# A graph-attention layer in which the first norm, and a quarter of the attention probabilities, are transposed by way of DRAM and VectorE

### Which function is being tuned?

```python
nx = _ln(x, ln1_g, ln1_b)
q, k, v = nx @ wq + bq, nx @ wk + bk, nx @ wv + bv            # 8 heads of 32 each
bias = jnp.where(adj > 0, 0.1 * adj * adj, -jnp.inf)[:, None]
attn = jax.nn.softmax(jnp.einsum('bhqd,bhkd->bhqk', q, k) / np.sqrt(HD) + bias, axis=-1)
out = jnp.einsum('bhqk,bhkd->bhqd', attn, v)                  # heads put side by side
x1 = x + (out @ wo + bo)
n2 = _ln(x1, ln2_g, ln2_b)
return x1 + gelu(n2 @ w1 + b1) @ w2 + b2                      # w1: 256 x 1024, w2: 1024 x 256
```

### What was edited?

The first norm from unit 5 on is scaled by GpSimd in two operations, written to DRAM by one transfer, read back by four transfers with its 32x32 blocks rearranged (in runs of 32 elements, 128 bytes), and each block is turned by VectorE (`nx_blocks`). From slot 4 on, the first four heads of the first graph of a unit go the same way, by way of `prob_dram`, and into `sneg`, which is free by then. TensorE makes the other 12 of 16 transposes of the probabilities. The products with the values now wait once for both graphs.

```diff
 # sync engine, one slot (before: load_x, load_adj, load_x_res, store of y, each behind its wait)
+            def move_blocks(g):
+                sp.wait_ge(p_nx, g - 4 * UNIT)
+                sp.dma_start(nx_dram.rearrange("(j p) d -> p j d", p=P), nx[:, :, :]).then_inc(dma_zo, 16)
+            def take_blocks(g):
+                sp.wait_ge(dma_zo, 2 * (g - 4 * UNIT))
+                for b in range(4):
+                    sp.dma_start(nx_z[32 * b:32 * b + 32, :, :, :],
+                                 nx_dram.rearrange("(a t) (k b d) -> b t k a d", t=32, b=4, d=32)[b]).then_inc(dma_z, 16)
+            def move_probs(g):
+                sp.wait_ge(p_prob, g + QUARTER)
+                sp.dma_start(prob_dram, prob[:, 0, 0:4, :].rearrange("p h t -> p (h t)")).then_inc(dma_po, 16)
+            def take_probs(g):
+                sp.wait_ge(dma_po, 2 * (g - 3 * UNIT))
+                for b in range(4):
+                    sp.dma_start(sneg[32 * b:32 * b + 32, 0, 0:4, :].rearrange("p h (a t) -> p h a t", t=32),
+                                 prob_dram.rearrange("(a q) (h b t) -> b q h a t", q=32, b=4, t=32)[b]).then_inc(dma_p, 16)
             def slot(g, par, has):
+                    move_blocks(g + 2 * UNIT)
+                    load_x(g + 4 * UNIT, par)
+                    take_blocks(g + 2 * UNIT)
                     load_adj(g + 2 * UNIT)
+                    move_probs(g)
                     load_x_res(g + UNIT, 1 - par)
+                    take_probs(g)
                     sp.dma_start(rows(outs, g - 3 * UNIT), y[1 - par][:, :, :]).then_inc(dma_out[1 - par], 16)
 # GpSimd
+            def ln1_apply(g, par):
+                pool.wait_ge(p_rs1, g + UNIT)
+                wait(pool, d_nxF, g - 5 * UNIT)
+                pool.tensor_tensor(nx[:, :, :], x_in[par][:, :, :], mv1[:, :, 0:1].to_broadcast([P, GG, D]),
+                                   ALU.subtract).then_inc(p_xm, UNIT)
+                pool.wait_ge(p_xm, g - 4 * UNIT)
+                pool.tensor_tensor(nx[:, :, :], nx[:, :, :], rs1[:, :].unsqueeze(2).to_broadcast([P, GG, D]),
+                                   ALU.mult).then_inc(p_nx, UNIT)
             def slot(g, par, has):
+                    pool.wait_ge(d_hlo, g - 3 * UNIT + 6)
+                    ln1_apply(g + 2 * UNIT, par)
                     scale_prob(g, 0)
                     scale_prob(g, 1)
 # TensorE
                     pe.wait_ge(d_v, (ahead if has(1) else g) + UNIT)
-                    prob_transpose(g, 0, 0)
-                    prob_transpose(g, 0, 1)
+                    prob_transpose_second(g)
                     prob_transpose(g, 1, 0)
                     prob_transpose(g, 1, 1)
-                if has(2):
-                    nx_transpose(g + 2 * UNIT)
 # ScalarE
-                    nxT_high(g + 2 * UNIT)
+                    nxF_high(g + 2 * UNIT)
 # VectorE
+            def nx_blocks(g):
+                dve.wait_ge(dma_z, 8 * (g - 4 * UNIT))
+                dve.transpose(nxT[:, :, :].rearrange("p k t -> p (k t)"), nx_z[:, :, :, :].rearrange("p k a d -> p (k a d)")).then_inc(d_nxF, UNIT)
+            def probT_blocks(g):
+                dve.wait_ge(dma_p, 8 * (g - 3 * UNIT))
+                dve.transpose(probT[:, 0, 0:4, :].rearrange("p h q -> p (h q)"),
+                              sneg[:, 0, 0:4, :].rearrange("p h t -> p (h t)")).then_inc(d_probT, QUARTER)
             def slot(g, par, has):
-                    ln1_apply(g + 2 * UNIT, par)
 ...
                     h_low(two_ago, 0)
+                    nx_blocks(g + 2 * UNIT)
-                    probT_out(g, 0, 0)
                     probT_out(g, 0, 1)
                     probT_out(g, 1, 0)
                     probT_out(g, 1, 1)
+                    probT_blocks(g)
                     h_high(two_ago, 1)
```

More of the change, by code:

```diff
@@ L83, in gnn_layer @@
         nx = sb("nx", [P, GG, D])
+        nx_z = sb("nx_z", [P, DC, GG * 4, 32])
+        prob_dram = nc.dram_tensor("prob_dram", [P, 4 * P], F32, kind="Internal").ap()
+        nx_dram = nc.dram_tensor("nx_dram", [T, D], F32, kind="Internal").ap()
         sb("phase_nxT", [P, 16])
@@ L115, in gnn_layer @@
         y = [sb(f"y{i}", [P, GG, D]) for i in range(2)]
+        nxT = sb("nxT", [P, DC, T])
         dense = sb("dense", [P, 512], F32R)
@@ L138, in gnn_layer @@
         d_st1, d_mv1, p_ve1, p_rs1, d_nx = sem("d_st1"), sem("d_mv1"), sem("p_ve1"), sem("p_rs1"), sem("d_nx")
+        dma_po, dma_p = sem("dma_po"), sem("dma_p")
+        dma_zo, dma_z, p_xm, p_nx, d_nxF = sem("dma_zo"), sem("dma_z"), sem("p_xm"), sem("p_nx"), sem("d_nxF")
         s_nxT, a_nxT, d_nxT = sem("s_nxT"), sem("a_nxT"), sem("d_nxT")
@@ L216, in _, with early @@
             load_x_res(UNIT, 1)
-            def slot(g, par, has):
+            def move_blocks(g):
+                sp.wait_ge(p_nx, g - 4 * UNIT)
+                sp.sem_inc(sp_alone, 1)
+                sp.dma_start(nx_dram.rearrange("(j p) d -> p j d", p=P), nx[:, :, :]).then_inc(dma_zo, 16)
+            def take_blocks(g):
+                sp.wait_ge(dma_zo, 2 * (g - 4 * UNIT))
+                sp.sem_inc(sp_alone, 1)
+                for b in range(4):
[3 more added lines that the diff above has]
+                sp.wait_ge(p_prob, g + QUARTER)
+                sp.sem_inc(sp_alone, 1)
+                sp.dma_start(prob_dram, prob[:, 0, 0:4, :].rearrange("p h t -> p (h t)")).then_inc(dma_po, 16)
+            def take_probs(g):
+                sp.wait_ge(dma_po, 2 * (g - 3 * UNIT))
+                sp.sem_inc(sp_alone, 1)
+                for b in range(4):
+                    sp.dma_start(sneg[32 * b:32 * b + 32, 0, 0:4, :].rearrange("p h (a t) -> p h a t", t=32),
+                                 prob_dram.rearrange("(a q) (h b t) -> b q h a t", q=32, b=4, t=32)[b]).then_inc(dma_p, 16)
+            def slot(g, par, has):
+                if has(2):
+                    move_blocks(g + 2 * UNIT)
+                if has(4) and has(2):
+                    load_x(g + 4 * UNIT, par)
+                if has(2):
+                    take_blocks(g + 2 * UNIT)
+                if has(1) and has(2):
+                    sp.wait_ge(d_bias, g + 2 * UNIT)
+                    sp.sem_inc(sp_alone, 1)
+                    load_adj(g + 2 * UNIT)
+                if has(0):
+                    move_probs(g)
+                if has(-1) and has(1):
+                    sp.wait_ge(d_x1, g)
+                    sp.sem_inc(sp_alone, 1)
+                    load_x_res(g + UNIT, 1 - par)
+                if has(0):
+                    take_probs(g)
+                if has(-3):
+                    sp.wait_ge(d_y, g - 2 * UNIT)
+                    sp.sem_inc(sp_alone, 1)
+                    sp.dma_start(rows(outs, g - 3 * UNIT), y[1 - par][:, :, :]).then_inc(dma_out[1 - par], 16)
+            def early(g, par, has):
                 if has(4) and has(2):
@@ L222, in slot, with rest @@
                     load_x(g + 4 * UNIT, par)
+                rest(g, par, has)
+            def rest(g, par, has):
                 if has(1) and has(2):
@@ L234, in slot @@
                     sp.dma_start(rows(outs, g - 3 * UNIT), y[1 - par][:, :, :]).then_inc(dma_out[1 - par], 16)
-            for s in range(-1, FIRST):
-                slot(UNIT * s, s % 2, lambda k: s + k >= 0)
+            for s in range(-1, FIRST - 1):
+                early(UNIT * s, s % 2, lambda k: s + k >= 0)
+            move_blocks(UNIT * (FIRST + 1))
+            load_x(UNIT * (FIRST + 3), 1)
+            take_blocks(UNIT * (FIRST + 1))
+            rest(UNIT * (FIRST - 1), 1, lambda k: True)
             pipeline(sp, slot)
@@ L313, in prologue @@
                 rstd1(5 * UNIT)
+                pool.wait_ge(s_nxT, 5 * UNIT)
+                ln1_apply(5 * UNIT, 1)
                 rstd2(1 * UNIT)
@@ L377, in prob_transpose, with prob_transpose_second, weigh_values @@
                 mm.then_inc(s_probT, QUARTER)
-            def weigh_values(g, par):
+            def prob_transpose_second(g):
+                j, half = 0, 1
+                pe.wait_ge(p_prob, g + HALF)
+                for i in range(4):
+                    mm = nc.tensor.transpose(att[:, 2 * j + half, i * P:(i + 1) * P], prob[:, j, 4 * half + i, :],
+                                             ident[:, :])
+                mm.then_inc(s_probT, HALF)
+            def weigh_values(g, par, together=False):
                 pe.wait_ge(d_v, g + UNIT)
                 for j in range(GG):
-                    pe.wait_ge(d_probT, g + HALF * (j + 1))
+                    pe.wait_ge(d_probT, g + (UNIT if together else HALF * (j + 1)))
                     for hh in range(NH):
@@ L447, in slot @@
                         pe.wait_ge(d_x1, before)
-                    weigh_values(before, 1 - par)
+                    weigh_values(before, 1 - par, True)
                 if has(-2):
@@ L602, in prologue @@
                 pe.wait_ge(a_h, 12)
-                nx_transpose(5 * UNIT)
```

(18 more changed lines are left out.)

### What did one profiled run look like?

The page is one execution under the profiler, slowest core; times in us unless marked ns, Lnnn a source line. Parts: engine busy times, 40 slices in busy tenths (PEclk is TensorE's granted clock), DMA queues, the critical chain, the costliest instruction groups (busy, mean ns, idle before and its releaser), DMA issues.

```text
span 719.9 us, 22087 instructions
## 1 busy us (share of the span) xinstructions
PE 711.4 (99%) x7500; PEld 693.1 (96%) x7500; DVE 608.0 (84%) x2162; ACT 488.2 (68%) x1575; POOL 284.0 (39%) x328
## 2 busy tenths in 40 slices
PE   8999999999999999999999999999999999999997
PEld 7889999999999999999999999999999999999997
DVE  6999888798887888878799787988878899877874
ACT  4887757777566767657776567766657776667731
POOL 2363444423444333444323444233444324444410
PEclk9999999999999999999999999999999999999999
DMA  9110111111111100111101111110111101110000
GB/s 290 41 38 25 53 52 54 51 26 43 33 51 51 51 23 28 51 51 51 51 22 32 48 51 51 40 33 29 51 51 51 36 27 40 37 38 31 17 15 31
DMA packets 37539, 33.23 MB, mean 46 GB/s; under 512 B 2304, under 2 KB 37120, under 8 KB 37504
## 3 DMA queue, kind: packets, MB, share of 16 engines
q1 hardware_dynamic: 36416, 31.74, 14.2%
q10 hardware_dynamic: 1088, 1.05, 0.4%
HBM read 24.39 MB, written 8.39 MB: 46 GB/s over the span
## 4 chain that ended last, share of the span: by engine, by line
PE 94%; DVE 3%; issue 1%; POOL 1%; DMA 1%; ACT 0%; SPq 0%; DVEq 0%; POOLq 0%; ACTq 0%
PE step L164 30%; PE mlp L169 24%; PE att L375 7%; PE mix L169 6%; PE mix L164 6%; PE att L169 6%; PE att L366 5%; PE mix L386 4%; PE step L402 3%; PE step L340 2%; DVE sneg L810 1%; DMA cols_in<-in_vec_cols_dram 1%; POOL prob L278 0%; DVE st L764 0%; DVE nx L775 0%
## 5 line engine op out<-in xcount | busy, mean ns | idle before, releaser
L278 POOL TENSOR_TENSOR prob<-prob,rinv 128x512 f32<-128x512 f32 x128 | 130.6, 1042 | 370.7 <-DVE rinv L817 370.6
L662 ACT ACTIVATE prob<-sneg,mneg 128x128 f32<-128x128 f32 x512 | 198.3, 390 | 3.4 <-DVE mneg L810 1.9
L169 PE MATMUL mlp<-w_lo,h_hi 128*128 128x256 f32 x512 | 145.8, 285 | 0.2 <-DVE h_lo L759 0.2
L169 PE MATMUL mlp<-w_hi,h_lo 128*128 128x256 f32 x512 | 142.9, 279 | 0.0
L169 PE MATMUL mlp<-w_hi,h_hi 128*128 128x256 f32 x512 | 142.9, 279 | 0.0
L654 ACT ACTIVATE h<-step,bias_col 128x256 f32<-128x256 f32 x192 | 79.0, 473 | 80.4 <-DVE h_lo L759 45.0
L810 DVE CUSTOM_DVE_ANT_0 sneg<-att,edge_bias 128x128 f32<-128x128 f32 x512 | 114.6, 285 | 0.3 <-issue 0.2
L759 DVE TENSOR_TENSOR h_lo<-h,h_hi 128x512 fp32r<-128x512 f32 x128 | 99.6, 778 | 12.8
L164 PE MATMUL step<-n2T_hi,w_lo 128*128 128x256 f32 x384 | 110.2, 287 | 0.0
L164 PE MATMUL step<-n2T_hi,w_hi 128*128 128x256 f32 x384 | 107.4, 280 | 0.0
L164 PE MATMUL step<-n2T_lo,w_hi 128*128 128x256 f32 x384 | 107.1, 279 | 0.0
(11 more groups left out here) (116 smaller groups left out, 1881.2 us busy)
## 6 DMA issues: line engine op xcount, KB each, us to landing
x_in<-in_x_dram SPq DMA_DIRECT2D x32, 256.0 KB, 2.7
x_res<-in_x_dram SPq DMA_DIRECT2D x32, 256.0 KB, 2.7
out_dram<-y SPq DMA_DIRECT2D x32, 256.0 KB, 2.2
adj_in<-in_adj_dram SPq DMA_DIRECT2D x32, 128.0 KB, 2.5
w_raw<-in_L_gnn_w_dram SPq DMA_DIRECT2D x2, 1024.0 KB, 9.0
wq_raw<-in_L_gnn_wq_dram ACTq DMA_DIRECT2D x1, 256.0 KB, 4.1
wk_raw<-in_L_gnn_wk_dram ACTq DMA_DIRECT2D x1, 256.0 KB, 4.4
wv_raw<-in_L_gnn_wv_dram ACTq DMA_DIRECT2D x1, 256.0 KB, 5.5
```

Source lines behind the costliest of these rows:

```text
L169: mm = nc.tensor.matmul(psum, l, r[:, k, :], start=first and t == 0, stop=last and t == 2, skip_group_check=skip)
L278: pool.tensor_tensor(prob[:, j, heads, :], prob[:, j, heads, :], rinv[:, j, heads].unsqueeze(2).to_broadcast([P, 4, P]), ALU.mult).then_in ...
L662: e = act.activation(prob[:, j, hh, :], sneg[:, j, hh, :], ACT.Exp, bias=mneg[:, j, hh:hh + 1], scale=-1.0, accum_out=lsum[:, j, hh:hh + 1])
```

### How fast was the old version?

| | |
|---|---|
| median of 3 runs | 723.1 us |
| the profiled execution's own time | 721.63 us |
| its span in the profile | 719.9 us |
| busy: TensorE, VectorE, ScalarE, GpSimd | 711.4, 608.0, 488.2, 284.0 us |
| granted TensorE clock | 1.00 |
| queue of the sync engine: packets, MB, share of 16 DMA engines | 36416, 31.74, 14.2% |

### Faster or slower?

Faster: a run takes 0.79% less time than it did.

The changed kernel takes 717.23 us (median of 4 runs, 715.95 to 717.94) against 722.67 us in the same comparison. The ratio is 0.9921, 95% interval 0.9908 to 0.9933: faster by 0.8%, 5.4 us between the medians. The profiled execution took 715.95 us, its span is 714.2 us. The forecast was 748 us and slower.

What follows compares the result with a forecast made beforehand. TensorE, busy 99% of the span, was taken to bound the kernel; its 24 us saving alone would give 699 us. Late scores were to cost 0.9 us over 28 units, 25 us, giving 748 us, between 706 and 825 in 8 of 10.

Steps and rivals of the forecast that it cites:

- TensorE bounds the kernel: Whole loop: TensorE is busy for 99% of the span and nothing else holds the chain of waits.
- 24 us leave it: Transposes on TensorE: 0.44 us less in each of 27 norms and 28 units of probabilities, 11.9 + 12.3 us.
- the case that nothing else moves: Whole kernel: TensorE's 24 us come off in full, giving 699 us.
- The trips by way of DRAM: Norm, then probabilities on the in-order sync queue: probabilities in DRAM near 316, loads 3 to 7 us, scores at 320 to 324.
- each of 28 units loses 0.9 us: Next unit's scores start likeliest at about 322, costing 0.9 us a unit, 25 us over 28 units.
- the sign: Direction of the change for the whole kernel: slower 0.71, faster 0.24, within 0.2% 0.05.
- GpSimd could scale the norm only from the low part: GpSimd before the norm's trip: starts after VectorE's low part at 305.9, two operations of some 1.3 us, until near 308.7.
- The loads in 128-byte runs: Probabilities' loads back from DRAM: 2,048 runs of 128 bytes, priced by no row, need 3 to 7 us.
- VectorE's stretch before the scores: Copies end at 320.92, scores start at 321.24; with one more block transpose and TensorE 0.9 us earlier, no gain.
- The sum: Whole kernel: 0.9 us over 28 units makes 25 us, so 748 us.
- The strongest way to the other side: Short runs stream as fast as long ones, TensorE waits for neither trip: most of 24 us comes, 702 us.

### Why was the prediction wrong?

What decided the time: the loop's second slots have the gain of the transposes that left TensorE (20.88 us for 21.73), its first slots lost it and more (22.25 us), and 5.4 us are left. In the first of the loop's two slots, 12 times, TensorE waits 1.3 us for VectorE before the next unit's scores, 15.8 us by the profile. Behind it stand a load of ScalarE's GELU table after a wait, 1.28 us, and two operations on VectorE (`h_hi` and `h_lo`, the two parts of the GELU's output) that take 2.5 us instead of 1.1 beside GpSimd's bias additions. With that load alone moved ahead of the wait, the changed kernel took 699.9 us instead of 717.2; with the additions alone cut to 8 of 256 columns, 699.4 us. The same load moved in the kernel before changed nothing (721.7 us, ratio 1.0002).

What the prediction said, point by point:

- TensorE bounds the kernel, and 24 us leave it. Right: its busy time fell by 22.7 us, and without the waits the kernel took 699.9 us, where the prediction had 699 us for the case that nothing else moves. The slots in which TensorE waits for nobody take 20.86 us instead of 21.73.
- The trips by way of DRAM are worse than VectorE's stretch, and the probabilities land so late that each of 28 units loses 0.9 us. This is the step that failed and made the sign wrong: no slot waited for a trip, as both were still made in the kernel of 699.9 us. It was argued that GpSimd could scale the norm only from the low part that VectorE ends near 6 us after the scores. That was the wrong row: the wait is for the third of four low parts, and VectorE makes it at the head of the slot. GpSimd started at 2.7 us after the scores (300.94 against 298.23) and took 1.04 us for each of its two operations, where 1.3 had been said. So the sync queue was all but free when the probabilities were ready: their store went out 10.8 us after the scores, where 13.6 had been said, and 0.4 us after GpSimd had ended them.
- The loads in 128-byte runs take 3 to 7 us. Inside the range: 2.6 us to issue the four, and 2.7 us from the last issue to landing, 4.7 us from the first. They land 18.1 us after the scores and are used at 21.3.
- VectorE's stretch before the scores has so little room that a unit gets none of the gain. Right for half of the units in the loop, and there even too small: with 0.3 us of room and 0.7 us more work, that slot went from 21.73 to 22.25 us. It is the loop's first, where the table comes late. In the second slot the stretch starts 1.4 us earlier after the scores and runs undisturbed, and the slot took 20.88 us. So one more step failed, to multiply one slot by 28: the loop holds two slots that differ, and in the kernel before they took the same 21.73 us only because TensorE hid the difference.
- The sum. The 0.9 us of a unit go with scores at 322.1; from the rounded 322 and the 321.24 of before they would be 0.76 us, and the sum 744 us. The sign is the same.
- The strongest way to the other side, that TensorE waits for neither trip and the time is 702 us. Its condition came true and its time did not, since it left out the stretch on VectorE that the same prediction had found.

Of the two parts, the norm by way of DRAM alone gave 721.9 us (ratio 0.9999): 0.43 us won in one slot and 0.50 lost in the next. The probabilities alone gave 715.5 us (0.9913). For them VectorE trades one copy of 0.68 us for one block transpose of 0.70 us in the same stretch. The norm adds 0.70 us to that stretch and takes 0.73 us of work from an earlier place, ahead of a wait of VectorE for TensorE (1.13 us before the copy of `v` at 310.73, in the kernel before). Both parts together earn the whole sum once the stretch has room.

The SBUF page of the Trainium skill (SBUF — State Buffer, "SBUF: two separate sides") says that VectorE and GpSimd share one pair of ports, that one engine holds it for a whole instruction, and that VectorE needs it for its fast modes or two SBUF operands. The trace agrees: beside GpSimd's additions the cast that makes `h_hi` took 0.94 and not 0.43 us, and the subtraction of two SBUF operands that makes `h_lo` 1.59 and not 0.69. They ended at 315.56 and 317.25, after the additions that ran beside them (315.27 and 316.70). In the other slot a block transpose kept its 0.70 us and the three copies from PSUM their 1.89 us beside the same additions.

Why the load stands behind the wait in one slot and before it in the other was not tried further. The Trainium skill, in ScalarE activation tables: per-element evaluation and per-set limits, "Table sets in the compiler and the runtime", says that the back end places the loads block by block. Both placements are in one loop body here, so the trace adds that two copies of the same code got different ones.

### What carries over to other kernels?

- Where a loop body holds several copies of a slot, read each copy before multiplying. Equal lengths in the kernel before say only that the busiest engine hid the difference; work taken from that engine brings it out.
- Work moved from the bounding engine to another goes into a particular stretch of the other engine's order. Ask how long that stretch is in its worst copy and what runs beside it, rather than how busy the engine is (VectorE was busy 84 and 85% of the time).
- When a saving comes back only in part, look at what comes ahead of the new wait. A table load moved by one line, worth nothing before, was worth 17 us after.

### What did the runs show of the hardware?

- Runs of 128 bytes took less of the DMA engines' time than feared. The change added 163952 - 36416 = 127,536 packets, 112,640 of them such runs, and the queue's share of 16 engines went from 14.2% of 719.9 us to 33.0% of 714.2 us: 16 x (235.7 - 102.2) = 2,136 us, 16.7 ns for each added packet. A trip's 2,048 runs over 16 engines are about 2.1 us by that mean, an estimate, less than the 2.6 us that the queue takes to issue its four loads.
- An issue is not free: 0.63 us for each load of 512 short runs (2.62 us for four), 0.38 us for a load of 256 KB in runs of 1 KB (`x_in`).
- A round trip of 256 KB through DRAM took about 2.4 us out and 4.7 us back, with 0.1 us for the sync engine to see a landing (one store of the norm landed at 132.99 us, and the first load behind it was issued at 133.07). The medians from issue to landing are 2.2 and 2.4 us for the stores of 256 KB, 2.6 and 2.7 us for the loads of 64 KB, and 2.8 us for a load of 256 KB (`x_in`), so the size counts little. The Trainium skill's page DMA: Bandwidth & Descriptors, "Anatomy of one DMA — SWDGE (gpsimd) path", puts the fixed part of a transfer issued by GpSimd at about 2 us, most of it waiting for the write to be confirmed; the transfers here are issued by the sync engine, and their times are near that.
- After the table load's 1.28 us the first GELU started at once (load at 312.26, GELU at 313.56). The Trainium skill's page ScalarE: Activation LUTs, "What ACT_TABLE_LOAD costs", gives 1283 ns for the load, which the trace shares, and another 1380 ns of drain, which this trace does not show.
